# Moving one reciprocal within VectorE's part of an attention slot

## The chip, the core and the metric

One Trainium2 chip, one NeuronCore, one launch of one program. The metric is the device time of that launch in microseconds (us). The program runs alone on its core, so there is one span and no other core to wait for. Five engines work from queues of their own, in the order written, and meet through semaphores: TensorE (PE; its weight loads are shown apart as PEld), VectorE (DVE), ScalarE (ACT), GpSimd (POOL), and SyncE (SP), which issues the DMAs.

## The reference, cut to what matters

Eight sequences of 512 tokens by 512 channels go through attention with 16 heads of 32 channels, a layer norm, a gated feed-forward block with 4096 hidden units, and a second layer norm. The change touches the attention alone:

```python
qkv = einsum('bsh,oh->bso', hidden_states, w_qkv)      # 8 x 512 x 1536
scores = einsum('bhqd,bhkd->bhqk', q, k) * scale       # per head 512 x 512
scores = where(causal, scores, finfo.min)
probs = softmax(scores, axis=-1)
attn = einsum('bhqk,bhkd->bhqd', probs, v)
x = layernorm(x + einsum('bsh,oh->bso', attn, w_o))
x = layernorm(x + ffn(x))
```

The row sums of the exponentials divide the probabilities; that division is done here as a reciprocal on VectorE and a multiplication on GpSimd.

## The kernel before

The program has two phases one after the other. The first (`attention_phase`) writes the normed tokens to DRAM, the second (`feed_forward_phase`) reads them back; nothing of the second starts before the first is over. The first takes about 915 of 2924 us.

**Slots.** The attention phase runs over batches of 16 slots, one head entering per slot; the first and the last batch are written out and the six between them are the body of one hardware loop (`batches`, L237 on VectorE), with a short tail of two more slots with heads in them at the end. A head is worked on in several slots in turn, set by the lags in `attention_phase` (`LAG_EXP` 1, `LAG_NORM` 2, `LAG_T` 3, `LAG_PV` 4). For head h, with k = 0 to 3 the four blocks of 128 query rows or key columns:

- slot h: TensorE makes the scores (L363), VectorE masks and scales them and takes the row minimum (L613), block k having 128(k+1) columns;
- slot h+1: ScalarE takes the exponential and the row sums (L494);
- slot h+2: VectorE takes the reciprocal of the four row sums (L602), GpSimd multiplies the four blocks by it (L682, one instruction a block, shortest first);
- slot h+3: TensorE transposes the probabilities (L371; four blocks of 128x128 for k = 0, then three, two, one), ScalarE copies the upper part out of PSUM (L448), VectorE subtracts to get the lower part (L542, `pT_l`), 512, 384, 256, 128 wide;
- slot h+4: TensorE multiplies by the values (L382, L384).

So each slot holds work of five heads. TensorE's queue in a slot goes, for each k: scores, a quarter of the slot's projection work (L352), values, transposes. Before the transposes of k = 0 it waits until all four blocks have been multiplied:

```python
if k == 0:
    pe.wait_ge(norm_done, count * TT + TT)
pe.wait_ge(t_free, use + 1)
```

VectorE's queue in a slot goes, before the change: reciprocal; then for each k the mask and the lower part, followed by whatever that k carries of this slot: the sum of the two halves of the output (`a_sum`, L628, in even slots at k = 0), the lower part of a projection (`project_low`: `v_pad` at k = 1 and k = 3 in slots 4, 5, 14 and 15, `qk_stage` at k = 3), the residual (L588 to L592, slots 6 to 9), and in slot 10 three small steps of a Newton iteration at k = 1 (L638 to L643) and then the norm of the tokens (L648). `head_in` says which head a slot has at a given lag.

GpSimd's queue in a slot has the power for the layer norm (slot 10, L675), then the four multiplications, which wait for the reciprocal of the same slot, then in slots 6 to 9 one split of the next batch's input (L688):

```python
wait_apart(pool, passed, inv_done, count + 1)
for k in range(TT):
    p = probs[:, h % 4, PCOL[k]:PCOL[k] + P * (k + 1)]
    pool.tensor_scalar(p, p, row_inv[:, h % 4, k:k + 1], 1.0, ALU.mult, ALU.mult).then_inc(norm_done, 1)
```

Of the kernel before, what the change touches and what calls it, by code (L numbers as in the profile page):

```python
# [32 lines left out]
TT = SEQ // P  # L33
# [31 lines left out]
def wait_apart(eng, passed, semaphore, value):  # L65


    eng.wait_ge(semaphore, value)
    eng.sem_inc(passed, 1)


def f32(ap):
    return ap.bitcast(F32)
# [5 lines left out]
def attention_phase(nc, bank, xT_dram, x_dram, wqkvT, woT, tri, ident_dram, x1_dram, x1T_dram, qk_dram):  # L79
# [28 lines left out]
    row_sum = plan("row_sum", [P, 4, TT], F32)  # L108
    row_inv = plan("row_inv", [P, 4, TT], F32)
# [21 lines left out]
    exp_done, inv_done, norm_done = sem("exp_done"), sem("inv_done"), sem("norm_done")  # L131
# [16 lines left out]
    def head_in(b, s, lag, cur, prev):  # L148


        if s >= lag:
            return (b * HEADS + (s - lag), s - lag) if cur and s - lag < HEADS else None
        return (b * HEADS - (lag - s), s - lag + HEADS) if prev else None

    def pair_in(b, s, cur, prev):

        if s % 2:
            return None
        if s >= LAG_PAIR:
            return (b * 8 + (s - LAG_PAIR) // 2, (s - LAG_PAIR) // 2) if cur else None  # L160
        return (b * 8 - (LAG_PAIR - s) // 2, 8 - (LAG_PAIR - s) // 2) if prev else None

    def group_in(b, s, cur, prev):

        if s % 4 != 1:
            return None
        if s >= LAG_SPLIT:
            return (b * GROUPS + (s - LAG_SPLIT) // 4, (s - LAG_SPLIT) // 4) if cur else None
        return (b * GROUPS - (LAG_SPLIT - s) // 4, GROUPS - (LAG_SPLIT - s) // 4) if prev else None
# [4 lines left out]
    def projections(cur, prev, nxt):  # L174

        plan_ = {}
        if cur:  # L180
            plan_ = {0: [("q", 2)], 1: [("k", 2)], 2: [("q", 3)], 3: [("k", 3)],
                     4: [("v_second", 0), ("v_second", 1)], 5: [("v_second", 2), ("v_second", 3)]}
        if prev:
            for t in range(TT):
                plan_[OUT_SLOT + t] = [("out", t)]
        if nxt:
            plan_.update({10: [("q", 0)], 11: [("k", 0)], 12: [("q", 1)], 13: [("k", 1)],
                          14: [("v_first", 0), ("v_first", 1)], 15: [("v_first", 2), ("v_first", 3)]})
        placed, use, high = {}, 0, 0
        for s in sorted(plan_):  # L190
            for kind, n in plan_[s]:
                placed.setdefault(s, []).append((kind, n, use, high))
                use += 1
                high += kind != "out"
        return placed

    def split_after(todo, s, k):

        return [work for i, work in enumerate(todo.get(s, ())) if (i + 1) * TT // len(todo[s]) == k + 1]
# [6 lines left out]
    def use_base(b, cur, prev):  # L206
        if not prev:
            return PRE
        return b * 20 + 4 if cur else BATCH * 20 + 4 - 8
# [10 lines left out]
    def t_use(b, s, k, cur, prev):  # L220
        if not prev:
            return (s - LAG_T) * TT + k
        return b * 68 - 16 + s * TT + k + (4 if s > 14 else 2 if s > 11 else 0)
# [20 lines left out]
    with block as block:  # L244
# [294 lines left out]
        def _(dve):  # L539
            def low(out, whole, high):  # L540

                return dve.tensor_tensor(out, whole, high, ALU.subtract)  # L542
# [51 lines left out]
            def body(b, cur, prev, nxt):  # L594
                base, todo = use_base(b, cur, prev), projections(cur, prev, nxt)
                for s in range(SLOTS):
                    n_head, t_head = head_in(b, s, LAG_NORM, cur, prev), head_in(b, s, LAG_T, cur, prev)
                    pair, group = pair_in(b, s, cur, prev), group_in(b, s, cur, prev)
                    if n_head:
                        count, h = n_head  # L600
                        dve.wait_ge(exp_done, count * TT + TT)
                        dve.reciprocal(row_inv[:, h % 4, :], row_sum[:, h % 4, :]).then_inc(inv_done, 1)  # L602
                    for k in range(TT):
                        if cur:

                            n = P * (k + 1)
                            if k == 0 and (s >= 4 or prev):

                                before = (t_use(b, s - 1, TT, cur, prev) if s else
                                          t_use(b - 1, SLOTS - 1, TT, True, not isinstance(b, int) or b > 1))  # L610
                                dve.wait_ge(t_done, before)
                            wait_apart(dve, passed, s_done, (b * HEADS + s) * TT + (k + 1))
                            dve.tensor_tensor_reduce(  # L613
                                probs[:, s % 4, PCOL[k]:PCOL[k] + n], s_bank[k % 2][:, 0:n], mask[:, SEQ - n:SEQ],
                                -SCALE, 3.0e38, ALU.add, ALU.min, neg_max[:, s % 4, k:k + 1]).then_inc(s_masked, 1)
                        if t_head:
                            n = SEQ - k * P
                            dve.wait_ge(t_high, t_use(b, s, k, cur, prev) + 1)
                            low(pT_l[:, TCOL[k]:TCOL[k] + n], t_bank[k % 2][:, 0:n],
                                f32(pT_h[:, TCOL[k]:TCOL[k] + n])).then_inc(t_free, 1)  # L620
                        if k == 0 and pair:
                            count, p = pair
                            dve.wait_ge(o_low, count + 1)
                            if p % 2 == 0 and (p or prev):

                                dve.wait_ge(a_split, (b * GROUPS + p // 2) if s >= LAG_PAIR else (b * GROUPS - (GROUPS - p // 2)))
                            r = 64 * (p % 2)
                            dve.tensor_tensor(a_sum[r:r + 64, :], o_bank[p % 2][0:64, :], lo_part[:, :],  # L628
                                              ALU.add).then_inc(o_free, 1)
                        for kind, n, use, high in split_after(todo, s, k):  # L630
                            if kind == "out":
                                add_residual(b, base + use, use % 2, n)
                            else:
                                project_low(high_base(b) + high, use % 2, kind, n)
                        if s == NORM_SLOT and k == 1 and prev:

                            dve.wait_ge(pow_done, b)
                            dve.tensor_tensor(newton[:, :], var_eps[:, :], rstd[:, :], ALU.mult).then_inc(newton_step, 1)  # L638
                            dve.wait_ge(newton_step, b * 3 - 2)
                            dve.scalar_tensor_tensor(newton[:, :], newton[:, :], -0.5, rstd[:, :], ALU.mult,  # L640
                                                     ALU.mult).then_inc(newton_step, 1)
                            dve.wait_ge(newton_step, b * 3 - 1)
                            dve.scalar_tensor_tensor(rstd[:, :], newton[:, :], 1.5, rstd[:, :], ALU.add,  # L643
                                                     ALU.mult).then_inc(newton_step, 1)
                        if (s, k) in NORM_STEPS and prev:
                            t = NORM_STEPS.index((s, k))
                            dve.wait_ge(newton_step, b * 3)
                            dve.tensor_scalar(y[:, t, :], y[:, t, :], mean_var[:, t, 0:1], rstd[:, t:t + 1],  # L648
                                              ALU.subtract, ALU.mult).then_inc(x1_done, 1)
                    for t in X1T_SLOTS.get(s, ()):  # L650
                        if prev:
                            dve.wait_ge(t_high, x1T_use(b, t, cur) + 1)
                            dve.tensor_copy(x1_stage[:, t % 2, 256:], t_bank[t % 2][:, 256:]).then_inc(t_free, 1)
                    if group:
                        count, c = group
                        dve.wait_ge(a_high, count + 1)
                        low(a_l[:, c, :], a_sum[:, :], f32(a_h[:, c, :])).then_inc(a_split, 1)
                    if s == NEXT_SLOT - 1 and prev:
                        dve.wait_ge(y_agg, b * TT)
                        dve.tensor_scalar(var_eps[:, :], mean_var[:, :, 1], EPS, None, ALU.add).then_inc(var_done, 1)  # L660
# [874 lines left out]
```

## Time and profile before

| | us |
|---|---|
| median of 3 runs | 2920.22 (2919.53 to 2923.66) |
| the profiled execution, its own time | 2925.44 |
| its span, first to last instruction | 2923.7 |
| attention phase in it, roughly | 0 to 915 |
| one batch of the loop (255.8 to 361.7) | 105.9 |
| TensorE busy, share of the span | 94% |
| VectorE, ScalarE, GpSimd busy | 61%, 43%, 29% |
| mean granted TensorE clock | 0.977 |

The profiled execution is 5.2 us above the median; a duration read from the trace belongs to it. In the rows further on, a time is in us from the span's start, a mean is in ns, and the brackets at the end of a row hold how long the engine sat idle before it and what released it.

### The profile page before, as it was taken

Reading aid. Unit: us, or ns where it says so; the run is one execution under the profiler, and the core shown is the slowest. Engines: PE = TensorE matmul, PEld = TensorE weight load, DVE = VectorE, ACT = ScalarE, POOL = GpSimd, SP = SyncE. Lnnn points to the kernel's source line nnn. Section 1 sums busy time; section 2 is a strip of 40 time slices with the busy share of each in tenths; the row PEclk is TensorE's granted clock in tenths of the full one; section 3 lists DMA queues with packets and bytes.
Section 4 is the critical chain, followed back from the end, with each engine's and each line's share of the span. In section 5 each row is a group of like instructions: output and inputs, shape, how many; then the busy total and the mean of one; then the engine's idle time right before and its main releaser. Section 6 shows DMA issues by size and latency. Waiting matters only on the chain.

```text
span 2923.7 us, 42074 instructions
## 1 busy us (share of the span) xinstructions
PE 2748.1 (94%) x13314; PEld 2293.6 (78%) x13314; DVE 1770.7 (61%) x3727; ACT 1256.7 (43%) x2934; POOL 845.0 (29%) x988
## 2 busy tenths in 40 slices
PE   4999999999993799999899999999999999999998
PEld 3888788788872687777688888888888888888886
DVE  3787787787885999999643333353333345333334
ACT  2877777677772333443332222232222233222221
POOL 1433343333331344444331111132111123111112
PEclk9999999999996899999999999999999999999999
DMA  5556556556643655555464433436443345434341
GB/s 174 148 145 177 156 144 184 141 148 173 162 123 123 238 196 213 196 203 215 172 232 178 161 163 140 184 144 238 158 179 146 158 166 195 187 130 194 130 175 63
DMA packets 140028, 493.45 MB, mean 169 GB/s; under 512 B 11568, under 2 KB 44464, under 8 KB 115248
## 3 DMA queue, kind: packets, MB, share of 16 engines
q1 hardware_dynamic: 139824, 491.11, 48.8%
q8 instruction: 82, 1.34, 0.2%
q14 instruction: 122, 1.00, 0.1%
HBM read 356.84 MB, written 134.22 MB: 168 GB/s over the span
## 4 chain that ended last, share of the span: by engine, by line
PE 52%; DVE 13%; issue 2%; DMA 1%; POOL 0%; SPq 0%; ACT 0%; DVEq 0%; POOLq 0%; ACTq 0%
PE bank L934 17%; PE bank L935 17%; PE bank L936 17%; DVE acc L1233 2%; DVE bits_a L1192 1%; DVE hid L1252 1%; DVE w_d L1206 1%; DVE bits_b L1189 1%; DVE bits_b L1194 1%; DVE wg L1217 1%; DVE wd L1222 1%; DVE w_g L1206 1%; DVE wu L1217 1%; DMA x_next<-x1T_scratch 1%; DVE w_u L1206 1%
## 5 line engine op out<-in xcount | busy, mean ns | idle before, releaser
L1414 POOL TENSOR_TENSOR inter_l<-hid,inter_h 128x512 fp32r<-128x512 f32 x256 | 350.1, 1368 | 1355.1 <-ACT inter_h L1037 1355.1
L1233 DVE TENSOR_TENSOR acc<-acc,bank 128x512 f32<-128x512 f32 x512 | 349.1, 685 | 308.6 <-PE bank L936 299.6
L682 POOL TENSOR_SCALAR probs<-probs,row_inv 128x128 f32<-128x128 f32 (+3 forms) x512 | 263.0, 532 | 542.0 <-DVE row_inv L602 542.0
L934 PE MATMUL bank<-wd,inter_h 128*128 128x512 f32 x1024 | 400.3, 391 | 6.6 <-DVE acc L1233 6.5
L935 PE MATMUL bank<-wd,inter_h 128*128 128x512 f32 x1024 | 398.9, 390 | 0.0
L936 PE MATMUL bank<-wd,inter_l 128*128 128x512 f32 x1024 | 398.9, 390 | 0.0
L934 PE MATMUL bank<-bx_h,wu 128*128 128x512 f32 x896 | 350.0, 391 | 20.7 <-ACT u_u L1037 10.2
L934 PE MATMUL bank<-bx_h,wg 128*128 128x512 f32 x896 | 352.6, 394 | 13.3 <-ACT bank L1037 11.7
L1252 DVE TENSOR_TENSOR hid<-hid,bank 128x512 f32<-128x512 f32 x192 | 131.6, 686 | 383.7 <-PE bank L936 381.5
L935 PE MATMUL bank<-bx_l,wg 128*128 128x512 f32 x896 | 350.4, 391 | 0.0
L936 PE MATMUL bank<-bx_h,wg 128*128 128x512 f32 x896 | 350.3, 391 | 0.0
L935 PE MATMUL bank<-bx_l,wu 128*128 128x512 f32 x896 | 349.6, 390 | 0.0
L936 PE MATMUL bank<-bx_h,wu 128*128 128x512 f32 x896 | 349.5, 390 | 0.0
L542 DVE TENSOR_TENSOR pT_l<-bank,pT_h 128x512 fp32r<-128x512 f32 (+3 forms) x512 | 250.3, 489 | 92.7 <-ACT pT_h L448 85.1
L494 ACT ACTIVATE probs<-probs,neg_max 128x128 f32<-128x128 f32 (+3 forms) x512 | 285.3, 557 | 19.1 <-issue 19.1
L448 ACT ACTIVATE pT_h<-bank 128x512 fp32r<-128x512 f32 (+3 forms) x512 | 223.7, 437 | 156.0 <-PE bank L371 153.1
L1037 ACT ACTIVATE inter_h<-hid 128x512 fp32r<-128x512 f32 x256 | 160.5, 627 | 259.0 <-DVE hid L1252 144.4
L363 PE MATMUL bank<-k_st,q_st 128*128 128x256 f32 (+2 forms) x512 | 214.3, 419 | 51.6 <-DVE neg_max L613 44.8
L613 DVE CUSTOM_DVE_ANT_0 probs<-bank,mask 128x128 f32<-128x128 f32 (+3 forms) x512 | 244.6, 478 | 12.2 <-PE bank L363 6.2
L934 PEld LDWEIGHTS bank<-wd,inter_h 128*128 128x128 f32 x1024 | 192.5, 188 | 52.3 <-issue 11.0
L371 PE MATMUL bank<-ident,probs 128*128 128x128 f32 x1280 | 226.9, 276 | 4.0 <-DVE pT_l L542 3.7
L936 PEld LDWEIGHTS bank<-wd,inter_l 128*128 128x128 f32 x1024 | 192.5, 188 | 40.2
(144 smaller groups left out, 5061.0 us busy)
## 6 DMA issues: line engine op xcount, KB each, us to landing
wg<-w_scratch SPq DMA_DIRECT2D x48, 1792.0 KB, 8.8
wu<-w_scratch SPq DMA_DIRECT2D x48, 1792.0 KB, 12.8
wd<-w_scratch SPq DMA_DIRECT2D x48, 1024.0 KB, 4.9
qk_scratch<-qk_stage SPq DMA_DIRECT2D x64, 512.0 KB, 2.9
q_st<-qk_scratch SPq DMA_DIRECT2D x128, 256.0 KB, 5.0
k_st<-qk_scratch SPq DMA_DIRECT2D x128, 256.0 KB, 7.1
w_scratch<-wg SPq DMA_DIRECT2D x16, 1792.0 KB, 8.8
w_scratch<-wu SPq DMA_DIRECT2D x16, 1792.0 KB, 5.8
```

The costliest lines, as they stand in the source:

```text
L363: pe.matmul(s_bank[k % 2][:, 0:n], q_st[:, st, g, k * P:(k + 1) * P], k_st[:, st, g, 0:n], start=True, stop=True).then_inc(s_done, 1)
L371: last = pe.transpose(t_bank[k % 2][:, (i - k) * P:(i - k + 1) * P], probs[:, h % 4, PCOL[i] + k * P:PCOL[i] + (k + 1) * P], ident[:])
L448: return act.activation(out, in_, ACT.Copy)
L494: act.activation(p, p, ACT.Exp, bias=neg_max[:, h % 4, k:k + 1], scale=-1.0, accum_out=row_sum[:, h % 4, k:k + 1]).then_inc(exp_done, 1)
L542: return dve.tensor_tensor(out, whole, high, ALU.subtract)
L613: dve.tensor_tensor_reduce(probs[:, s % 4, PCOL[k]:PCOL[k] + n], s_bank[k % 2][:, 0:n], mask[:, SEQ - n:SEQ], -SCALE, 3.0e38, ALU.add, ALU ...
L682: pool.tensor_scalar(p, p, row_inv[:, h % 4, k:k + 1], 1.0, ALU.mult, ALU.mult).then_inc(norm_done, 1)
L934: pe.matmul(out, a(0), b(0), start=start, stop=False, skip_group_check=True)
L935: pe.matmul(out, a(0), b(1), start=False, stop=False, skip_group_check=True)
L936: return pe.matmul(out, a(1), b(0), start=False, stop=stop, skip_group_check=True)
L1233: dve.tensor_tensor(a, a, d_bank[n % 2][:, :], ALU.add).then_inc(d_added, 1)
L1414: pool.tensor_tensor(inter[1][:, m, t, :], hid[:, 2 * m + t, :], f32(inter[0][:, m, t, :]), ALU.subtract).then_inc(inter_split, 1)
```

## The change

The reciprocal and its wait for the exponentials leave the head of VectorE's slot and go to the head of the round k == 2, behind everything of k == 0 and k == 1. Nothing is added or taken away.

```diff
                 for s in range(SLOTS):
                     n_head, t_head = head_in(b, s, LAG_NORM, cur, prev), head_in(b, s, LAG_T, cur, prev)
                     pair, group = pair_in(b, s, cur, prev), group_in(b, s, cur, prev)
-                    if n_head:
-                        count, h = n_head
-                        dve.wait_ge(exp_done, count * TT + TT)
-                        dve.reciprocal(row_inv[:, h % 4, :], row_sum[:, h % 4, :]).then_inc(inv_done, 1)
                     for k in range(TT):
+                        if k == 2 and n_head:
+
+                            count, h = n_head
+                            dve.wait_ge(exp_done, count * TT + TT)
+                            dve.reciprocal(row_inv[:, h % 4, :], row_sum[:, h % 4, :]).then_inc(inv_done, 1)
                         if cur:
```

VectorE, slot 7 of the loop body, before (behind `mean_var`, the last step of slot 6; the reciprocal is L602, masks are L613):

```order
L592 BN_AGGR mean_var<-stats 128x2
L602 RECIPROCAL row_inv<-row_sum 128x4
L68 ISA
L613 ISA probs,neg_max<-bank,mask 128x128
L613 ISA neg_max 128x1
L618 REGISTER_ALU
L542 TENSOR_TENSOR pT_l<-bank,pT_h 128x512
L68 REGISTER_ALU
L613 ISA probs,neg_max<-bank,mask 128x256
L613 ISA neg_max 128x1
L618 REGISTER_ALU
L542 TENSOR_TENSOR pT_l<-bank,pT_h 128x384
```

The same place in the changed kernel, where the lines from L602 on stand one or two further down (masks are L614, the reciprocal is L604):

```order
L68 ISA
L614 ISA probs,neg_max<-bank,mask 128x128
L614 ISA neg_max 128x1
L619 REGISTER_ALU
L542 TENSOR_TENSOR pT_l<-bank,pT_h 128x512
L68 REGISTER_ALU
L614 ISA probs,neg_max<-bank,mask 128x256
L614 ISA neg_max 128x1
L619 REGISTER_ALU
L542 TENSOR_TENSOR pT_l<-bank,pT_h 128x384
L604 RECIPROCAL row_inv<-row_sum 128x4
L68 REGISTER_ALU
```

The reciprocal has moved behind two masks and two lower parts, 128 and 256, 512 and 384 wide.

VectorE, slot 10 of the loop body, the changed kernel, from the second lower part on (`newton` and `rstd` are the Newton iteration, L649 is the norm of the tokens):

```order
L542 TENSOR_TENSOR pT_l<-bank,pT_h 128x384
L639 TENSOR_TENSOR newton<-var_eps,rstd 128x4
L640 ISA
L641 SCALAR_TENSOR_TENSOR newton<-newton,rstd 128x4
L643 REGISTER_ALU
L644 SCALAR_TENSOR_TENSOR rstd<-newton,rstd 128x4
L604 RECIPROCAL row_inv<-row_sum 128x4
L68 REGISTER_ALU
L614 ISA probs,neg_max<-bank,mask 128x384
L614 ISA neg_max 128x1
L619 REGISTER_ALU
L542 TENSOR_TENSOR pT_l<-bank,pT_h 128x256
```

Here the reciprocal now stands behind the Newton steps as well, and in front of the mask of 384 columns.

## Rows read from the trace of the kernel before

**Rows 1.** By stretch: us; busy PE, PEld, DVE, ACT, POOL; clock; DMA; GB/s.
```profile
255.80:361.70 105.90, 99.72 (x608) 87.12 (x608) 83.80 (x268) 79.61 (x241) 39.02 (x69) 0.98 0.60 159
...
359.80:366.70 6.90, 4.22 (x12) 3.64 (x13) 4.01 (x12) 3.46 (x10) 2.05 (x4) 0.51 0.02 6
```
**Rows 2.** Who waited for whom, 100 to 900 us: total us, times, longest.
```profile
POOL probs L682 <- DVE row_inv L602: 465.5, 115, 11.1
...
DVE pT_l L542 <- ACT pT_h L448: 81.0, 161, 1.3
...
PE bank L363 <- DVE neg_max L613: 38.3, 30, 5.6
...
PEld bank L371 <- POOL probs L682: 0.6, 1, 0.6
```
**Rows 3.** Timeline, fourth batch, slot 7 to the transposes of slot 8: start, us, what.
```profile
405.38 0.14 DVE L602 RECIPROCAL row_inv<-row_sum 128x4 f32<-128x4 f32 x1
...
405.73 2.06 POOL L682 TENSOR_SCALAR probs<-probs,row_inv 128x128 f32<-128x128 f32 x4 [2.67 <-DVE row_inv L602]
...
407.23 0.55 DVE L613 CUSTOM_DVE_ANT_0 probs<-bank,mask 128x384 f32<-128x384 f32 x1
...
409.70 0.59 PEld L371 LDWEIGHTS bank<-ident,probs 128*128 128x128 f32 x4
409.93 0.60 PE L371 MATMUL bank<-ident,probs 128*128 128x128 f32 x4
```
**Rows 4.** Timeline, fourth batch, slot 5 to the transposes of slot 6.
```profile
392.50 0.17 DVE L602 RECIPROCAL row_inv<-row_sum 128x4 f32<-128x4 f32 x1
392.58 0.26 DVE L613 CUSTOM_DVE_ANT_0 probs<-bank,mask 128x128 f32<-128x128 f32 x1
...
395.97 0.55 DVE L613 CUSTOM_DVE_ANT_0 probs<-bank,mask 128x384 f32<-128x384 f32 x1
...
397.99 0.59 PEld L371 LDWEIGHTS bank<-ident,probs 128*128 128x128 f32 x4
```
**Rows 5.** Timeline, fourth batch, slot 4 to the transposes of slot 5.
```profile
390.33 0.55 DVE L613 CUSTOM_DVE_ANT_0 probs<-bank,mask 128x384 f32<-128x384 f32 x1
...
392.12 0.59 PEld L371 LDWEIGHTS bank<-ident,probs 128*128 128x128 f32 x4
```
**Rows 6.** Timeline, fourth batch, slot 10.
```profile
427.54 0.56 DVE L613 CUSTOM_DVE_ANT_0 probs<-bank,mask 128x384 f32<-128x384 f32 x1
...
428.36 0.54 DVE L648 TENSOR_SCALAR y<-y,mean_var,rstd 128x512 f32<-128x512 f32 x1
...
429.31 0.59 PEld L371 LDWEIGHTS bank<-ident,probs 128*128 128x128 f32 x4
```
**Rows 7.** Timeline, first batch, slot 7 to the transposes of slot 8.
```profile
100.31 0.55 DVE L613 CUSTOM_DVE_ANT_0 probs<-bank,mask 128x384 f32<-128x384 f32 x1
101.15 0.43 DVE L542 TENSOR_TENSOR pT_l<-bank,pT_h 128x256 fp32r<-128x256 f32 x1 [0.28 <-ACT pT_h L448]
101.69 0.42 PEld L371 LDWEIGHTS bank<-ident,probs 128*128 128x128 f32 x4 [0.27 <-issue]
101.72 0.63 PE L371 MATMUL bank<-ident,probs 128*128 128x128 f32 x4
```
**Rows 8.** Timeline, last batch, slot 12 to the transposes of slot 13.
```profile
860.96 0.55 DVE L613 CUSTOM_DVE_ANT_0 probs<-bank,mask 128x384 f32<-128x384 f32 x1
862.02 0.59 PEld L371 LDWEIGHTS bank<-ident,probs 128*128 128x128 f32 x4
```
**Rows 9.** Timeline, the loop edge between the third and the fourth batch.
```profile
361.75 0.18 DVE L602 RECIPROCAL row_inv<-row_sum 128x4 f32<-128x4 f32 x1 [5.88 <-ACT probs L494]
362.12 0.29 DVE L613 CUSTOM_DVE_ANT_0 probs<-bank,mask 128x128 f32<-128x128 f32 x1 [0.20 <-issue]
...
362.48 0.69 PE L363 MATMUL bank<-k_st,q_st 128*128 128x384 f32 x1 [4.56 <-DVE neg_max L613]
```
**Rows 10.** One instruction of GpSimd in the second phase: duration ns min/median/max.
```profile
L1414 POOL TENSOR_TENSOR inter_l<-hid,inter_h x256: 1280/1292/2277, 974.2 to 2903.1; 128x512 fp32r<-128x512 f32 x128
```

## The prediction

> **What bounds the kernel now.** I read the busy time by stretch first. In a batch of the loop TensorE is busy for 99.7 of 105.9 us and VectorE for 83.8 [rows 1]. TensorE takes its work in a written order and has nothing to catch up with, so what makes it stand still is paid in full. Then the list of waits [rows 2]. GpSimd waits 465.5 us for the reciprocal: it is idle for most of a slot, and looks as if it had all the time in the world. TensorE waits 38.3 us for masks, in 30 waits; the largest, four to five us each, are at the loop edges, where VectorE stands still for 5.88 us until its first instruction of the new round [rows 9]. TensorE's load for the transposes waits for GpSimd's product once, for 0.6 us, in the last batch. That is the wait to look at: the transposes of k = 0 in the next slot need all four products, and the change starts those products later.
>
> So the timeline of one slot is the view that decides [rows 3]. The reciprocal starts at 405.38, GpSimd's first product at 405.73, the last ends at 405.73 + 2.06 = 407.79. The weight load of the next slot's transposes, which is where TensorE waits, starts at 409.70. The product has 1.9 us in hand. In the changed order the reciprocal stands in front of the third mask, which starts at 407.23. From 405.38 to 407.23 is 1.85 us, which uses it up. This slot is the best placed of all.
>
> **The subtraction, slot by slot.** The reciprocal starts where the third mask starts now. From there to the end of the products is 0.35 + 2.06 = 2.41 us [rows 3]. From the end of a releasing instruction to TensorE's weight load I take 0.12: VectorE's lower part ends at 101.15 + 0.43 = 101.58 and the load behind it starts at 101.69 [rows 7]. That makes 2.54 us from the third mask, rounded up. Against this stands a little slack in TensorE. When it isn't waiting, a load runs 0.23 ahead of its transposes (409.70 and 409.93 [rows 3]); when it was, only 0.03 ahead and the four loads take 0.42 in place of 0.59 [rows 7]. I take 0.17 of slack. So a slot is late by (third mask + 2.54) - (load) - 0.17.
>
> - Slot 5: 395.97 + 2.54 - 397.99 - 0.17 = 0.35 us [rows 4].
> - Slot 4: 390.33 + 2.54 - 392.12 - 0.17 = 0.58, less 0.09, because here VectorE never waits in the slot and reaches the mask that much earlier without the reciprocal at its head: 0.49 [rows 5].
> - Slot 10: 427.54 + 2.54 - 429.31 - 0.17 = 0.60, less the same 0.09: about 0.5 [rows 6].
> - Slot 7: 0.0 [rows 3]. Slots 1, 3, 9 and 13 come out at zero as well, within 0.05; 0, 11 and 14 have 0.5 to 1.5 us in hand.
> - Slots 2, 6, 8 and 12, from the same two rows of each: 0.19, 0.26, 0.27, 0.28.
> - Slot 15: 0.35, but TensorE then stands at the loop edge for 4 to 5 us on VectorE's account [rows 9], so it is hidden in five of the six rounds.
>
> Together 2.34 us a batch. Do the slots add up? Only if VectorE doesn't use TensorE's pause to get ahead. In nearly every slot it waits for ScalarE's copy of transposed blocks, in front of the first or the second lower part (81.0 us in 161 waits, more than one a slot [rows 2]; one of them, 0.28 us, stands in [rows 7]). So it follows TensorE, the whole slot moves together, and the next slot is late by as much again. They add up.
>
> **The sum.**
> - Loop body: 6 x 2.34 = 14.0 us; 0.3 more in the second batch's slot 0, where no loop edge lies ahead, and 0.5 less in its slot 4, which has room: 13.8.
> - First batch. Slots 6 to 9 have no output projection, so TensorE's part is short and the products are due early: slot 7 is late by 100.31 + 2.54 - 101.69 - 0.17 = 0.99 [rows 7]. Slots 3 to 15 by the same subtraction: 0.37, 0.25, 0.97, 0.92, 0.99, 1.08, 0.62, 0.10, 0, 0.28, 0, 0.50, 0.28, in all 6.4. TensorE has small waits for masks there already, and a later TensorE loses them; I take off 0.5. 5.9.
> - Last batch. Slots 0 to 8 like the loop's, 1.6, and 0.35 of the slot before. From slot 9 on the projections of a next batch are missing: slot 12 is late by 860.96 + 2.54 - 862.02 - 0.17 = 1.31 [rows 8]. Slots 9, 10, 12, 13, 15 and the two heads in the tail: 0.61, 0.85, 1.31, 1.30, 1.36, 1.44, 1.27, in all 8.1, less 0.7 for waits that exist there now. 9.4.
> - Slot 10's products now run beside the norm of the tokens on VectorE (0.54 us at 428.36 [rows 6]). The profile has one GpSimd instruction that takes 1280 ns at best and 2277 at worst [rows 10], so a neighbour can stretch it. I take 0.3 us in each of 7 batches, between 0 and 0.54: 2.1.
> - The reciprocal itself. Its neighbour starts 0.08 us behind it (392.50 and 392.58 [rows 4]). At the head of the slot it mostly stood in front of a wait and cost nothing. In slot 10 it moves in front of the third mask [rows 6], for which TensorE waits there (one of the 30 waits of [rows 2]), though behind the Newton steps that made that mask late; 7 x 0.09 = 0.6 at most, taken whole. At the five loop edges the first mask comes that much sooner, at least 0.08 and at most 0.37 (361.75 to 362.12 [rows 9]): -0.4, the lower end, since the registers for the mask have to be set either way.
>
> 13.8 + 5.9 + 9.4 + 2.1 + 0.6 - 0.4 = 31.4, say 31 us. The second phase starts when the first is over and has no slack to give it back. SP's loads of the next input wait for GpSimd's split in slots 6 and 7, which comes some 2 us later. Each is used two slots on, 11 us at least, and I cost it at nothing. ScalarE isn't held by the product at all.
>
> On the neighbour of GpSimd's products the Trainium skill (GPSIMD Engine Reference, Key points) speaks against this change. It says that GpSimd shares its SBUF interfaces with VectorE and gets into contention with VectorE instructions that have two SBUF inputs or run in a two-port mode. The spread of [rows 10] agrees that something of the sort happens. By that rule the low part of the attention output (two inputs in SBUF) would matter too, in slot 5, where it starts as the products end. Without any stretch the sum is 29, with all of the 0.54 it is 33.
>
> On the reciprocal's own price the skill (VectorE: DVE Perf Modes, The DRAIN you can't avoid) says that the next instruction does not start until the pipe is empty, and that one that isn't held starts earlier. The rows show the second case, 0.08 us behind a start. By the first it would be 0.17 each, and the last two amounts would be +1.2 and -0.9, and the sum the same to 0.1 us.
>
> **Rivals.**
> 1. *Absorbed in part.* VectorE uses the pauses in slots 4 to 10, where it is loaded most, to get ahead, so that one pause serves several slots. Then each batch loses only its largest lateness, about 0.5 twice, and the ends of the phase half of what I have: 6 x 1.0 + 3 + 5 = 14 us slower. Against it are the waits for ScalarE in these slots. 2934.
> 2. *Worse.* TensorE's clock. Behind the loop edge's idle time the granted clock is 0.51, half of 2.4 GHz [rows 1]. If the pauses of a us and more in the first and last batch bring on some such stretches, each costs half of its 3 to 7 us: three of them +8. With products stretched in every slot by 0.2 and no slack in the loads, a further +10: 2969.
> 3. *No change.* The transposes have more in hand than the rows say, for instance if the last product matters only when its block is read. But the wait is for all four. 2920.
> 4. *Faster.* The place is the loop edge and the head of the slot: the first mask and the first lower part come earlier, five times by up to 0.37 and in some 30 waits for masks by 0.08 [rows 2, 9]: 1.9 + 2.4 = 4 us, if the late products cost nothing. That decides only if the hand-over from GpSimd to TensorE fits in slot 4, where it misses by half a us. It would need products that take 1.5 us and not 2.06. 2916.
>
> **The numbers.** My forecast has 0.78, rival 1 0.10, rival 2 0.05, no change 0.03, faster 0.04. Runs here can tell about 0.2% (6 us) from nothing. The sum is made against the profiled execution (2925.4, giving 2956), which is 5.2 above the median; on the median it gives 2920.2 + 31 = 2951. With no slack in the loads each of some 55 slots gets up to 0.17 more, and the neighbour's stretch 0.54: about +9 and +2. With a hand-over of 0.05 instead of 0.12, and slack of 0.23, some 38 late slots get 0.13 less: -5; with half of rival 1 another -8. That is 2938 to 2962; rival 1 and a part of 2 widen it to 2934 to 2965.
>
> **What would show it.** In the changed profile the list of waits should have TensorE's load of L371 waiting for GpSimd's product, in some 8 of 16 slots of a batch. These waits should be 0.2 to 0.6 us in the loop (slots 4, 5 and 10 longest, slots 7, 11, 14 none) and about 1 to 1.4 us in slots 5 to 8 of the first batch and 12, 13, 15 of the last. A batch of the loop should take 108.5 in place of 105.9. The second phase should be as long as before. The prediction is wrong if TensorE's load shows no such wait, if the batch in the loop is as long as now, or if the wait goes from slot to slot without lengthening the batch.

## The result, and the profile after

| | us |
|---|---|
| changed kernel, median of 4 runs | 2949.43 (2948.26 to 2953.43) |
| before, on the same chip, median of 4 | 2920.09 (2919.53 to 2923.66) |
| ratio, 95% interval | 1.010 (1.0083 to 1.0118) |
| profiled execution of the changed kernel | 2948.26, span 2946.5, clock 0.976 |

The change costs 29.3 us, 1%. The forecast was 2951, in a range of 2934 to 2965.

The execution of before that the prediction was read from took 2925.44. Another execution of the same kernel (e8_before_again below) took 2919.19, span 2917.4, close to the median. The two differ by 2.2 us in the first batch and by 3.7 us in one slot of the second. The changes by stretch are therefore taken against e8.

First the windows of the changed kernel: first batch, six loop batches, last batch up to the transposes of the last head, second phase (columns as in [rows 1]). A batch is taken to begin at its slot 0's weight load for the transposes of k = 0; the bounds below lie 0.07 us ahead of that load, in e8 0.14.

```profile
0.00:152.44 152.44, 106.49 (x584) 87.61 (x584) 81.98 (x251) 82.73 (x234) 43.79 (x67) 0.94 0.56 156
152.44:797.42 644.98, 608.91 (x3649) 517.20 (x3648) 499.00 (x1609) 471.13 (x1416) 235.99 (x414) 0.98 0.58 157
797.42:908.12 110.70, 95.38 (x545) 78.97 (x544) 84.24 (x268) 79.08 (x236) 39.33 (x74) 0.94 0.43 113
908.12:2946.50 2038.38, 1953.48 (x8538) 1605.32 (x8538) 1100.82 (x1601) 623.94 (x1048) 529.97 (x435) 0.98 0.45 175
```

The same four of before, in e8:

```profile
0.00:144.72 144.72, 102.57 (x583) 86.71 (x584) 81.35 (x249) 82.42 (x233) 43.49 (x67) 0.95 0.59 163
144.72:777.05 632.33, 597.66 (x3650) 522.63 (x3649) 503.12 (x1609) 471.51 (x1417) 234.81 (x414) 0.98 0.59 160
777.05:877.17 100.12, 90.62 (x547) 76.50 (x545) 83.79 (x269) 78.71 (x238) 38.12 (x73) 0.98 0.48 126
877.17:2917.40 2040.23, 1953.61 (x8538) 1604.68 (x8538) 1102.03 (x1604) 624.45 (x1049) 529.49 (x434) 0.98 0.45 174
```

The attention phase is later by 7.7, 12.65 and 10.6 us, together 31.0. The second phase is not longer (2038.4 and 2040.2), so the spans are 29.1 apart.

The list of waits of the changed kernel, 100 to 900 us, answers to [rows 2]:

```profile
POOL probs L683 <- DVE row_inv L604: 498.7, 122, 9.8
...
DVE pT_l L542 <- ACT pT_h L448: 107.6, 165, 2.0
...
PE bank L363 <- DVE neg_max L614: 27.3, 21, 5.0
PEld bank L371 <- issue: 23.0, 61, 0.6
...
PEld bank L371 <- POOL probs L683: 15.8, 18, 1.9
...
PE bank L371 <- POOL probs L683: 13.7, 28, 1.5
```

The load for the transposes waited for GpSimd's product once before; now this is the most frequent wait of TensorE's loads (18 + 61 times). In the loop the count it waits for stands in a register, and the profile puts much of that wait down to "issue"; both names have to be read. TensorE waits less for masks (21 times, was 30): it gets to them later.

Now the timelines. Fourth batch, slot 5 to the transposes of slot 6, which answers to [rows 4]:

```profile
402.08 0.17 DVE L604 RECIPROCAL row_inv<-row_sum 128x4 f32<-128x4 f32 x1
402.16 0.53 DVE L614 CUSTOM_DVE_ANT_0 probs<-bank,mask 128x384 f32<-128x384 f32 x1
...
402.45 2.06 POOL L683 TENSOR_SCALAR probs<-probs,row_inv 128x128 f32<-128x128 f32 x4 [4.18 <-DVE row_inv L604]
...
404.63 0.42 PEld L371 LDWEIGHTS bank<-ident,probs 128*128 128x128 f32 x4 [0.59 <-issue]
404.64 0.65 PE L371 MATMUL bank<-ident,probs 128*128 128x128 f32 x4 [0.16 <-POOL probs L683]
```

The products end at 402.45 + 2.06 = 404.51 and the load starts 0.12 later. The idle time in the brackets is not the price: this slot became 0.37 us longer, since a load that isn't waiting runs 0.23 ahead of its matmul [rows 3].

First batch, slot 7, which answers to [rows 7]:

```profile
101.59 0.53 DVE L614 CUSTOM_DVE_ANT_0 probs<-bank,mask 128x384 f32<-128x384 f32 x1
...
101.89 2.06 POOL L683 TENSOR_SCALAR probs<-probs,row_inv 128x128 f32<-128x128 f32 x4 [1.93 <-DVE row_inv L604]
...
104.00 0.42 PEld L371 LDWEIGHTS bank<-ident,probs 128*128 128x128 f32 x4 [1.32 <-POOL probs L683]
```

Last batch, slot 12 (to [rows 8]), and the last head in the tail:

```profile
876.23 2.06 POOL L683 TENSOR_SCALAR probs<-probs,row_inv 128x128 f32<-128x128 f32 x4 [4.88 <-DVE row_inv L604]
...
878.34 0.42 PEld L371 LDWEIGHTS bank<-ident,probs 128*128 128x128 f32 x4 [1.39 <-POOL probs L683]
...
905.66 2.48 POOL L683 TENSOR_SCALAR probs<-probs,row_inv 128x128 f32<-128x128 f32 x4 [3.86 <-DVE row_inv L604]
...
908.19 0.67 PEld L371 LDWEIGHTS bank<-ident,probs 128*128 128x128 f32 x4 [2.40 <-POOL probs L683]
```

TensorE's loads stand for 1.3 to 2.4 us in these stretches (its matmuls for 0.9 to 2.0). The last four loads take 0.67 us, not 0.42.

Slot 10 of the fourth batch, which answers to [rows 6] (GpSimd's third product in a row of its own):

```profile
433.14 0.14 DVE L639 TENSOR_TENSOR newton<-var_eps,rstd 128x4 f32<-128x4 f32 x1
433.32 0.16 DVE L641 SCALAR_TENSOR_TENSOR newton<-newton,rstd 128x4 f32<-128x4 f32 x1
433.52 0.16 DVE L644 SCALAR_TENSOR_TENSOR rstd<-newton,rstd 128x4 f32<-128x4 f32 x1
433.60 0.17 DVE L604 RECIPROCAL row_inv<-row_sum 128x4 f32<-128x4 f32 x1
433.78 0.56 DVE L614 CUSTOM_DVE_ANT_0 probs<-bank,mask 128x384 f32<-128x384 f32 x1
...
434.60 0.54 DVE L649 TENSOR_SCALAR y<-y,mean_var,rstd 128x512 f32<-128x512 f32 x1
434.78 0.81 POOL L683 TENSOR_SCALAR probs<-probs,row_inv 128x384 f32<-128x384 f32 x1
...
436.38 0.42 PEld L371 LDWEIGHTS bank<-ident,probs 128*128 128x128 f32 x4 [0.87 <-DVE pT_l L542]
436.38 0.65 PE L371 MATMUL bank<-ident,probs 128*128 128x128 f32 x4 [0.44 <-POOL probs L683]
```

The same slot of before, in e8:

```profile
420.34 0.59 POOL L682 TENSOR_SCALAR probs<-probs,row_inv 128x384 f32<-128x384 f32 x1
420.65 0.28 DVE L638 TENSOR_TENSOR newton<-var_eps,rstd 128x4 f32<-128x4 f32 x1
420.90 0.71 POOL L682 TENSOR_SCALAR probs<-probs,row_inv 128x512 f32<-128x512 f32 x1
420.97 0.65 DVE L640 SCALAR_TENSOR_TENSOR newton<-newton,rstd 128x4 f32<-128x4 f32 x1
421.65 0.17 DVE L643 SCALAR_TENSOR_TENSOR rstd<-newton,rstd 128x4 f32<-128x4 f32 x1
421.91 0.56 DVE L613 CUSTOM_DVE_ANT_0 probs<-bank,mask 128x384 f32<-128x384 f32 x1
...
422.53 0.39 PE L363 MATMUL bank<-k_st,q_st 128*128 128x256 f32 x1 [0.67 <-DVE neg_max L613]
```

In the changed kernel the load does wait for the products: it starts 0.12 behind their end (433.98 + 2.28 = 436.26), while the lower part that its bracket names had ended at 435.94. And yet the slot is no longer than before (-0.06 us), and the next is 0.15 shorter. Before, the first two Newton steps took 0.28 and 0.65 us, and each ended within 0.01 us of the product beside it (420.34 + 0.59 and 420.90 + 0.71). Now they take 0.14 and 0.16. The change takes GpSimd out of their way, and a TensorE wait of 0.67 for the next mask goes. The reverse is there too: the third product starts beside the norm and takes 0.81, not 0.59.

### The profile page after: what moved, and what is told of

It reads as the page before. It is cut to its first block, busy times and chain, and to the rows that moved or that the text cites. A ratio compares the mean times of both kernels' runs of the same rounds, so it can differ in the third digit from the quotient of the medians.

```text
span 2946.5 us, 42074 instructions
## 1 busy us (share of the span) xinstructions
PE 2764.2 (94%) x13314; PEld 2289.1 (78%) x13314; DVE 1766.0 (60%) x3727; ACT 1256.9 (43%) x2934; POOL 849.1 (29%) x988
## 4 chain that ended last, share of the span: by engine, by line
PE 52%; DVE 13%; issue 2%; DMA 1%; POOL 0%; SPq 0%; ACT 0%; DVEq 0%; POOLq 0%; ACTq 0%
PE bank L935 17%; PE bank L936 17%; PE bank L937 17%; DVE acc L1234 2%; DVE bits_a L1193 1%; DVE hid L1253 1%; DVE w_d L1207 1%; DVE bits_b L1190 1%; DVE bits_b L1195 1%; DVE wg L1218 1%; DVE wd L1223 1%; DVE w_g L1207 1%; DVE wu L1218 1%; DMA x_next<-x1T_scratch 1%; DVE w_u L1207 1%
## 5 line engine op out<-in xcount | busy, mean ns | idle before, releaser
L614 DVE CUSTOM_DVE_ANT_0 probs<-bank,mask 128x128 f32<-128x128 f32 (+3 forms) x512 | 244.0, 477 | 43.2 <-issue 34.8
L371 PE MATMUL bank<-ident,probs 128*128 128x128 f32 x1280 | 233.7, 281 | 24.4 <-POOL probs L683 18.8
```

What stands on the lines that cost most here:

```text
L371: last = pe.transpose(t_bank[k % 2][:, (i - k) * P:(i - k + 1) * P], probs[:, h % 4, PCOL[i] + k * P:PCOL[i] + (k + 1) * P], ident[:])
L614: dve.tensor_tensor_reduce(probs[:, s % 4, PCOL[k]:PCOL[k] + n], s_bank[k % 2][:, 0:n], mask[:, SEQ - n:SEQ], -SCALE, 3.0e38, ALU.add, ALU ...
```

## The experiments

The theory: TensorE waits for late products, slot by slot, by the prediction's subtraction. The rivals: VectorE's new order costs by itself, whatever the products do; or only part of each delay arrives.

### Where the reciprocal stands

**e1** and **e2**: the changed kernel, with the reciprocal one round earlier (shown) and one later (`k == 3`).

```diff
-                        if k == 2 and n_head:
+                        if k == 1 and n_head:
```

> The reciprocal stands at the head of the round k == 1, half as far back as in the change. Theory P (the slowdown is TensorE's wait for GpSimd's late products, and only what goes past the slack is paid): by the rows of the kernel before, the products then end before the load in every slot of the loop, and late are only some slots of the first batch (0.5 us in all) and of the last (1.5 us): 2920 to 2924 us, no wait of the loop's transposes for GpSimd. Rival V (what costs is the reciprocal in VectorE's path, in front of a mask for which TensorE waits, and no longer hidden in a wait at the head): half of the slowdown or more stays, 2932 to 2950. Rival L (cost in proportion to how far the products move, no threshold): about half, 2935.

Measured: 2928.51, ratio 1.0034 (1.0020 to 1.0048), 9 us slower. All forecasts missed. What ended the idle time before the loads and matmuls of L371, in e1 (us, times):

```profile
  DVE pT_l L542: 11.3, 26
  POOL probs L683: 9.3, 12
```

In the loop no product was late. The 12 waits are in the first and last batch (1.8 and 4.05 us longer than in e8, where 0.5 and 1.5 were expected); the two heads in the tail alone are late by 0.9 each. The other 2.6 us are in the loop, 0.37 a batch of it in slots 10 and 11. There all three Newton steps now run beside products (VectorE, then GpSimd):

```profile
423.98 0.33 DVE L639 TENSOR_TENSOR newton<-var_eps,rstd 128x4 f32<-128x4 f32 x1
424.34 0.54 DVE L641 SCALAR_TENSOR_TENSOR newton<-newton,rstd 128x4 f32<-128x4 f32 x1
424.91 0.63 DVE L644 SCALAR_TENSOR_TENSOR rstd<-newton,rstd 128x4 f32<-128x4 f32 x1
```
```profile
423.83 0.48 POOL L683 TENSOR_SCALAR probs<-probs,row_inv 128x256 f32<-128x256 f32 x1
424.28 0.59 POOL L683 TENSOR_SCALAR probs<-probs,row_inv 128x384 f32<-128x384 f32 x1
424.85 0.69 POOL L683 TENSOR_SCALAR probs<-probs,row_inv 128x512 f32<-128x512 f32 x1
```

The steps end at 424.31, 424.88 and 425.54, the products at 424.31, 424.87 and 425.54. A step that starts during a product ends with it.

> The reciprocal stands one round further back, behind the third mask and lower part. Theory P: every slot but 12, 14 and the one at the loop edge is late, by 1.0 to 1.9 us; the rows of the kernel before give 18 us in the first batch, 90 in the loop and 22 or more in the last, some 130 us in all; since the loop lost less in the change than the same arithmetic gave, 110 to 140: 3030 to 3060 us. Rival V: the reciprocal stands in front of another mask and costs what it costs in the change, 2945 to 2955. Rival L: three units where the change has two, 2965.

Measured: 3056.06, ratio 1.0471 (1.0454 to 1.0489), 136 us slower, inside the theory's range and far from the other forecasts. The same row of e2:

```profile
  POOL probs L683: 176.4, 139
```

One round later costs +9, two +29, three +136: what is late over what was in hand, and not a price for each round.

### Ends and loop apart

**e3**: only the written-out batches have the change. **e4**: the other way round (`0 if ... else 2`), only the six loop batches.

```diff
-                        if k == 2 and n_head:
+                        if k == (2 if isinstance(b, int) else 0) and n_head:
```

> The change in the first and the last batch and the tail alone; the loop body has the reciprocal at the head of the slot as before. Theory P with the sizes of the two traces: 5 us in the first batch and 10 in the last and the tail, 2934 to 2937 us, and no wait for GpSimd's products in the loop. Rival A (each batch loses only once or twice 0.5 us, the ends half of the sum): 2928.

Measured: 2937.71, ratio 1.0066 (1.0049 to 1.0082), +18.1, a little above the theory's range and far from the rival's. The first batch is 8.0 us longer than in e8, the loop 0.2, the last batch 11.3.

> The change in the loop body alone. Theory P by the prediction's sum: 14 + 2 us, 2936. By the two traces, where the loop's six batches moved apart by only 8 us though single batches lost 2.1 each: 2928 to 2934. With e3 the two parts should add up to the change's 29 us within 4; if they don't, the profile pair has a part that is neither (the loop edges).

Measured: 2934.45, ratio 1.0058 (1.0041 to 1.0075), +14.8, between the two forecasts. All of it is in the loop: that is 14.8 us longer than in e8, and the spans are 13.8 apart.

18.1 + 14.8 = 32.9 for a change of 29.3: the parts add up within the expected 4. The loop edges account for some of the rest: the five are 2.2 us shorter than e8's in the changed kernel, and not shorter (0.02) in e4, which has the same loop body. Two batches and the tail cost more than the six in the loop.

### Late products or VectorE's order

**e5**: the changed order, with short products (the columns from 128 on stay unnormalized).

```diff
-                            p = probs[:, h % 4, PCOL[k]:PCOL[k] + P * (k + 1)]
+                            p = probs[:, h % 4, PCOL[k]:PCOL[k] + P]
```

> The changed kernel, but GpSimd multiplies only the first 128 columns of each of the four blocks; the other columns of the probabilities stay unnormalized. The order of VectorE is the change's. Theory P: the products take about 1.4 us in place of 2.06 and end 0.6 to 0.7 us sooner, more than the 0.2 to 0.6 by which the loop's slots are late, so the loop loses nothing and the ends keep about 2 us: 2920 to 2925. Rival V (VectorE's order itself costs): 2945 to 2950, as with the change.

Measured: 2921.89 against 2918.96, ratio 1.0014 (1.0004 to 1.0023). In the loop the four products take 1.42 us, not 2.06, and about 3 us of the 29 are left, as the theory had it. That is a difference of two parts: the first and the last batch are 2.7 and 3.8 us longer than in e8, their loads still waiting, and the loop is 3.4 shorter. The gain is in slots 10 and 11 (0.48 and 0.21 a batch), of which more below.

**e7**: before, with a second reciprocal into a spare tile at k == 2, so that VectorE has the changed order and GpSimd is released as before.

```diff
+                        if k == 2 and n_head:
+                            dve.reciprocal(spare[:, :], row_sum[:, n_head[1] % 4, :])
```

> The kernel before with a second reciprocal, into a spare tile that nobody reads, where the change puts its one; no wait with it. It measures what the instruction costs there: Theory P: at most 0.09 us in the slots where VectorE sets the pace (4, 10, a few at the ends), 0 to 2 us in all: 2920 to 2922. Rival V: most of the change's 29 us.

Measured: 2915.36, ratio 0.9988 (0.9978 to 0.9997), 3.6 us faster, which neither forecast had; the gain is at the loop edges (below). In slot 10, where the spare instruction stands in front of the third mask, it costs 0.01 us. With e5 this refutes the rival on VectorE's order: without late products the order costs nothing.

**e6** and **e9**: before's order, with spare GpSimd instructions between the reciprocal and the products: e6 has the three below, about 1.8 us in sum, and e9 eight of 128 columns, about 2.8.

```diff
+                        for at, n in ((0, 512), (512, 352), (864, 352)):
+                            pool.tensor_scalar(spare[:, at:at + n], mask[:, 0:n], row_inv[:, h % 4, 0:1], 1.0, ALU.mult,
+                                               ALU.mult).then_inc(spare_done, 1)
```

> The kernel before with VectorE untouched; GpSimd, once the reciprocal is there, first makes three multiplications into a spare tile (512, 352 and 352 wide, about 1.8 us in all), then the four products. Theory P: the products end 1.8 us later, about as in the change (1.85 to 3 us there), TensorE's load for the transposes waits for them, and the time is 15 to 30 us longer: 2935 to 2950. Rival V: 2920 to 2923, since VectorE does what it did.

Measured: 2926.64, ratio 1.0024 (1.0014 to 1.0034), +7.7. The theory's forecast missed. It had taken 1.8 us for the change's delay, but the reciprocal moves by two masks and two lower parts and by all that VectorE waits between them, 1.85 us in slot 7 [rows 3], 3.47 in slot 5 [rows 4] and up to 3.96 in others. The loop's slots have 1.9 to 4 us in hand, so a fixed 1.8 makes none late. In slots 7 and 10 the load just reaches the products' end (0.12 behind it) and loses nothing. Only the ends pay, 3.2 and 3.5 us against e8.

> As e6, VectorE untouched, but GpSimd's extra work ahead of the four products is eight multiplications of 128 columns, about 2.8 us in place of 1.8. Theory P, by the margins that the kernel before has between its products' end and the load (1.9 to 4 us): at 1.8 us no slot of the loop was late, at 2.8 us those with under 2.75 in hand are, by 0.3 to 0.85 each, some 3.6 us in a batch: 22 in the loop, 7 and 10 or more at the ends, some 40 in all: 2950 to 2965 us. Rival L (cost in proportion to the delay): e6 lost 8 us for 1.8, so 12 for 2.8: 2931.

Measured: 2957.46, ratio 1.0137 (1.0121 to 1.0153), +38, as the theory had it, with before's order on VectorE untouched. The two load rows, e6's and e9's:

```profile
  POOL probs L689: 14.5, 16
```
```profile
  POOL probs L689: 53.6, 66
```

A delay of 1.8 us costs 8, one of 2.8 costs 38. Lateness alone is enough for the whole loss, and it starts at a threshold.

**e8**: before, with no edit, once more for its profile.

> The kernel before once more, for a second profile of it. The profile shown of before has its time 5 us above the median, and a wait of 2 to 3 us in slot 4 of the second batch that the changed kernel's profile has not. If that and the loop edges vary from run to run, this profile has them differently by some us, in the same code, and the spans of two single profiles (22.8 us apart) can't be held against the medians (29.3 us apart) to better than that. If they are fixed, this profile is like the first to 0.5 us at each edge.

Measured: 2919.19, span 2917.4. Each of the five loop edges is as long as in the first execution to 0.45 us.

### Slot 10

**e11**: before, with the change in slot 10 alone.

```diff
+                        if k == (2 if s == NORM_SLOT else 0) and n_head:
```

> The change in slot 10 of each batch alone, the head of the slot elsewhere. By the prediction's sum slot 10 costs 0.5 and 0.3 us in 7 batches: 2925. Theory C: what the late products cost there is given back by Newton steps without a neighbour, 0 to 1 us in all: 2918 to 2920, TensorE's wait of 0.67 for the mask gone and 0.8 to 0.9 for the products in its place.

Measured: 2919.75 against 2919.47, ratio 1.0001 (0.9992 to 1.0010). The prediction's terms for this slot would give +6. Against e8 slot 10 is 0.14 us longer a batch and slot 11 0.27 shorter. The load waits here as in the changed kernel, and the Newton steps take 0.14, 0.16 and 0.16 us:

```profile
425.36 0.42 PEld L371 LDWEIGHTS bank<-ident,probs 128*128 128x128 f32 x4 [0.87 <-DVE pT_l L542]
425.37 0.65 PE L371 MATMUL bank<-ident,probs 128*128 128x128 f32 x4 [0.44 <-POOL probs L683]
```

**e10**: before, with the Newton steps at k == 2, behind the products, and GpSimd's power (the last three lines) moved behind them too.

```diff
-                        if s == NORM_SLOT and k == 1 and prev:
+                        if s == NORM_SLOT and k == 2 and prev:
...
-                    if s == NORM_SLOT and prev:
-                        pool.wait_ge(var_done, b)
-                        pool.tensor_tensor(rstd[:, :], var_eps[:, :], neg_half[:, :], ALU.pow).then_inc(pow_done, 1)
```

> The kernel before, with slot 10 alone changed: GpSimd makes the power for the layer norm behind its four products, and VectorE makes the Newton steps one round later, behind the third lower part. Theory C (in the kernel before the three Newton steps, with two inputs in SBUF each, run beside GpSimd's products and take 1.1 us where they take 0.5 in the changed kernel, and that is what TensorE's wait of 0.67 us for the third mask is): the steps take about 0.5, the third mask starts 1.2 us sooner, the wait is gone, 0.5 to 0.7 us less in each of 7 batches: 2915 to 2917. Theory N (the steps and not the neighbour make the wait): the mask moves in front of them and the next one waits in its place, 2919 to 2921.

Measured: 2917.10, ratio 0.9993 (0.9984 to 1.0002), not clear of no change. The three steps take 0.16 us each and the 0.67 us wait for the mask is gone; up to the transposes of slot 11 0.94 us is gained. In the next slot 0.64 is given back, partly, it seems, because a norm now meets a product from its start:

```profile
426.45 0.97 DVE L648 TENSOR_SCALAR y<-y,mean_var,rstd 128x512 f32<-128x512 f32 x1
```

### The loop edge

e7 was faster than before, and 4.2 of its us were at the loop edges. **e12** is before with the spare reciprocal right behind the first one.

```diff
+                        dve.reciprocal(spare[:, :], row_sum[:, h % 4, :])
```

> The kernel before with a second reciprocal into a spare tile right behind the first. e7, with the second one at the change's place, was 3.6 us faster than the kernel before, 4.2 of it at the five loop edges. Theory B (the loop body is longer, and what VectorE waits at its edge hangs on where the body's instructions lie): again 2 to 5 us faster, the edges 11 to 12.3 us and not 12 to 13.7. Theory S (it is the second reciprocal's place): 2919 to 2921, edges as before.

Measured: 2912.53, ratio 0.9979 (0.9970 to 0.9988), 6.9 us faster than before and the fastest kernel here. What VectorE's first instruction of a round waits for, five edges, first in e8 and then in e12:

```profile
  ACT probs L494: 30.7, 5
```
```profile
  issue: 14.6, 3
  ACT probs L495: 10.0, 2
```

30.7 us became 24.6, for an instruction whose result nobody reads; in e7 they became 24.2. In before's other execution the sum was 30.9, and in e6 and e9, which have a spare tile too but no more VectorE instructions, 30.5 and 29.6. The gain is more than the 2 to 5 us expected. 4.35 us of it are at the edges, where VectorE has nothing to wait for and doesn't start: in [rows 9] its first instruction starts at 361.75, and ScalarE's last work on exponentials ahead of the edge had ended at 354.56. That the gain comes from the length or the place in memory of VectorE's code in the loop is only argued: no run here moved the code alone.

## Why the prediction was right, and the step that failed

The total was right (31 us forecast, 29.3 measured) and so was the mechanism. That it came so close is in part luck: some 5.7 us too much for slot 10 stand against too little in other slots and at both ends. With slot 10 at nothing the sum would have been about 26. By its own steps:

- **The wait.** "TensorE's load of L371 waiting for GpSimd's product": right. e5, e7 and e9 show that the late products are the cause and not VectorE's new order. The waits are more frequent than forecast: the load stands until the products are done in 13 slots of the fourth batch and not 8, in slots 1, 3, 7, 9 and 13 for only 0.20 to 0.24 us, which is no more than its usual lead over its matmul. The longest are 0.74 and 0.87 us (slots 4 and 10), where 0.6 was the most.
- **The subtraction.** From the third mask of before to the load it had 0.35 + 2.06 + 0.12 us. Measured in slot 5: 404.63 - 402.08 = 2.55. Slot by slot (fourth batch against e8), forecast and measured: slot 2, 0.19 and 0.28; 5, 0.35 and 0.37; 6, 0.26 and 0.26; 7, 0 and -0.09; 8, 0.27 and 0.27. Slots 3, 9 and 13 came out within 0.03 of zero. Too small: slot 12, 0.28 and 0.47, slot 15, 0.35 and 0.55, and slot 1, 0 and 0.18.
- **The slack.** Slots 1, 12 and 15 all follow a slot whose load did not wait, and there the 0.17 of slack should not have been taken off: behind a load that waited, the reciprocal stands 0.17 nearer to it than the third mask did in e8 (3.69 and 3.85 us in slot 5), behind one that didn't it stands just as far (3.83 and 3.83 in slot 12). In the second batch, where slot 0 is late too, slot 1 gives 0.04.
- **Slot 4.** It goes both ways: 0.49 was forecast and 0.09 and 0.24 measured in the fourth and fifth batch, but 0.60 to 0.70 in the other four, in all 2.9 us where 2.4 was forecast. In those two a ScalarE copy that waits for the DMA of `qk_scratch` stood for 1.18 and 1.03 us in e8 and for 0.59 and 0.42 in the changed kernel, so part of the delay was probably there already.
- **They add up.** Right. Slots 1 to 14 gave 1.55 to 2.07 us in each of the six batches, and little was got back (0.09, 0.15 and 0.09 in slots 7, 11 and 14).
- **Slot 10: the step that failed.** The terms were 0.5 a batch for the late load, 2.1 us for the stretched products and 0.6 for the reciprocal ahead of the mask, together some 5.7 us. Measured: -0.06 in the slot, -0.15 in the next, and nothing clear of zero in e11. The price side was right: the load waits, and the products take 2.28 us, 0.22 more than alone, where 0.3 was taken. e5 has VectorE's same order and products that take 1.66 us in this slot, and its slot 10 is 0.48 shorter than in e8 although its load still waits; so the products' lateness costs at least 0.42 us in the changed kernel. What was overlooked is the other side. The Newton steps stood in the same piece of timeline, 0.65 us for 128x4 elements, and the prediction used the neighbour's effect on the product only. The rule that it quoted from the Trainium skill (GPSIMD Engine Reference, Key points), on VectorE instructions with two SBUF inputs, fits those steps: they have two. The term for the reciprocal came to nothing as well: e7's spare one, at this place, costs 0.01.
- **Slot 15 and the edges.** "Hidden in five of the six rounds": the hiding is seen, its size isn't settled. VectorE's pause at the edge begins 0.25 us ahead of the late load in the changed kernel and 0.29 behind the load in e8, at each of the five edges, so the load is late inside the pause. Slot 15 is longer by 0.55, 2.8 us over the five rounds, and the five edges are shorter by 2.2, with the -0.4 for the reciprocal in it. But e4's are not shorter with the same loop body, so the edges vary by as much as this term.
- **The loop in sum.** 15.7 forecast with slot 10's terms, 12.65 measured. Without slot 10's 5.3 it would have been 10.4. Slots 1, 2, 4 and 12 came out 3.0 above their forecasts, slot 15 with the edges 1.5, and slots 7, 10, 11 and 14 gave back 2.4 where nothing was forecast.
- **First batch.** 5.9 forecast; measured 7.7, of which 0.7 stands before the first late slot and differs between executions of before as well. The load behind slot 7 waited 1.32 us, within the 1 to 1.4 expected.
- **Last batch and tail.** 9.4 forecast, 10.6 measured. The last head alone lost 2.8 us and not 1.27, slot 13 1.8 and not 1.30; slot 10 lost nothing (-0.3) where 0.85 was forecast. The last head's products took 2.48 us, the longest of them, 1.12 us, beside a lower part with two inputs in SBUF. And part of rival 2 is there: the clock of that stretch is 0.94 against 0.98 in e8, 13 us at half speed against 4 ((1 - 0.94) x 2 x 110.7). TensorE's loads had stood for 1.3 to 2.4 us at a time there, and the last four show the clock, 0.67 against 0.42. How much of the loss is the clock's was not measured apart.
- **Second phase.** Not longer, right (1.9 us shorter between these two executions).

Rival 1 would have left 2934: 6 us in the loop and 8 at the ends. e4 and e3 lose 14.8 and 18.1, so the pauses are not absorbed, at the ends least of all. Rival 3, no change, falls with the 29.3 us. Rival 4 needed products of 1.5 us. e5 has them at 1.42, and its loop is 3.4 us shorter, but through the Newton steps and not through the head of the slot; with the ends it comes out at +2.9, and not faster.

## What to carry to other kernels

An engine that idles for 465 us can still be due at one moment of each slot: read how long its result has in hand at the consumer, slot by slot, and move its releaser by less than that. Look at the batches that are written out ahead of and behind a loop as well, since less other work covers the same delay there; here they paid 18 of 33 us. And when GpSimd's work moves, ask what it leaves as well as what it meets.

## What the runs showed of the hardware

- **GpSimd and VectorE hold each other up until an instruction ends.** Small VectorE steps with two SBUF inputs take 0.14 to 0.16 us alone and 0.28 to 0.65 beside a product, and end with it, in five out of five rows above. The product is held as well when VectorE comes first: 0.81 for 0.59 beside the norm. The Trainium skill (SBUF — State Buffer, Who interferes with whom) says that whichever of the two starts first has the shared ports for the whole instruction and the other blocks. The Newton rows agree to 0.01 us. Larger ones are held for a little less than that. Behind the end of its neighbour, that third product takes 0.45 us more (0.59 alone), the last product of the tail 0.57 (0.70 alone), and the lower part of the attention output, in the tail, 0.54 (0.69 alone): each about 0.15 less than its own time, as if it began while it was held. The norm needs 0.28 (0.54 alone), in e10 as in slot 11 of before; the norm at 434.60 starts when a product has 0.20 us to go and takes 0.54, so it loses nothing.
- **The hand-over from GpSimd to TensorE's load is 0.12 us in the loop and 0.05 at the ends** (404.51 to 404.63, and 878.29 to 878.34). In the loop the wait compares with a register, at the ends with a constant; no run changed that alone.
- **VectorE stands some 4 to 7 us at a loop edge** (30.7 us in the five of e8, 32.0 in the changed kernel, 24.2 and 24.6 in e7 and e12), and a spare instruction in the loop body made the kernel 3.6 and 6.9 us faster.
